# A graph and transformer kernel: the product of W and a with 128 columns, and another order in the head

### Which function is being tuned?

```
h = relu(layernorm(x))                    # x: 64 x 128 x 256
# graph layer
h  = h @ W                                # W: 256 x 256
s1, s2 = h @ a[:256], h @ a[256:]         # a: 512 x 1
e  = leaky_relu(s1[:, :, None] + s2[:, None, :]) * adj
x  = x + elu(softmax(e) @ h + beta * h)
# attention layer, 8 heads
h  = relu(layernorm(x))
o  = softmax(masked(q k^T * scale)) v     # q, k, v = h @ w_qkv, masked by adj
o  = o @ w_proj + b_proj
x  = x + o + layernorm(o) * gamma + ln_beta
```

### What was edited?

The tile `a_t` grows from four columns to two blocks of 128 columns, of which VectorE clears all and ScalarE then writes two each; the product of W and a streams 128 columns per block and its copy reads two of each. W is transposed and copied ahead of a. The spread of beta goes to bank 5 and behind the first graph product, and TensorE's wait for the diagonal is dropped. Calls of filling products are added, lengthened or moved.

```diff
-        a_t = sb("a_t", [P, 2 * C])
+        a_t = sb("a_t", [P, C, P])
-        WT, WA, BETA = (1, 2), 0, 3
+        WT, WA, BETA = (1, 2), 0, 5
@@ wa_product
-                        mm = pe.matmul(banks[:, WA, 8 + 2 * c:10 + 2 * c], wt[:, f, c * P:(c + 1) * P],
-                                       a_t[:, :].rearrange("p (k f) -> p f k", f=C)[:, f, :], start=(f == 0), stop=(f == C - 1))
+                        mm = pe.matmul(banks[:, WA, P + c * P:P + (c + 1) * P], wt[:, f, c * P:(c + 1) * P], a_t[:, f, :],
+                                       start=(f == 0), stop=(f == C - 1))
@@ order of TensorE
             keep_warm(7, 14)
-            a_turn()
             w_turn(0)
             w_turn(1)
+            a_turn()
             keep_warm(7, 2)
             wa_product()
             z0_turn(0, 1)
             z0_turn(1, 1)
+            keep_warm(7, 3)
+            gat_product(0)
             beta_spread_product()
-            gat_product(0)
-            pe.wait_ge(beta_ready, 1)
             gat_product(1)
             s2_turn(0)
-            keep_warm(7, 4)
+            keep_warm(7, 5)
             s2_turn(1)
+            keep_warm(7, 2)
             pe.wait_ge(e0_ready, 1)
             z0_turn(2, 2)
-            keep_warm(7, 6)
+            keep_warm(7, 7)
             gat_product(2)
...
             s2_turn(4)
-            keep_warm(7, 2)
+            keep_warm(7, 4)
             pe.wait_ge(x1_ready, 2)
             z0_turn(6, 2)
             s2_turn(5)
-            keep_warm(7, 5)
+            keep_warm(7, 6)
             gat_product(6)
...
             s2_turn(6)
+            keep_warm(7, 2)
             z1_turn(0)
             s2_turn(7)
             pe.wait_ge(e0_ready, 7)
             att0(2, 2)
-            keep_warm(7, 3)
             p0_turn(4, 2)
@@ ScalarE
-                act.activation(a_t[:, :], banks[:, WA, 0:2 * C], ACT.Copy).then_inc(a_t_ready, 1)
+                act.wait_ge(a_t_cleared, 1)
+                act.activation(a_t[:, :, 0:2], banks[:, WA, 0:2 * C].rearrange("p (k f) -> p f k", f=C), ACT.Copy).then_inc(a_t_ready, 1)
...
-                act.activation(wx[:, :, D:DS], banks[:, WA, 8:8 + 2 * C].rearrange("p (c k) -> p c k", k=2), ACT.Copy).then_inc(wx_ready, 1)
+                act.activation(wx[:, :, D:DS], banks[:, WA, P:P + C * P].rearrange("p (c k) -> p c k", k=P)[:, :, 0:2], ACT.Copy).then_inc(wx_ready, 1)
...
-            a_t_copy()
             wt_copy(0)
             wt_copy(1)
+            a_t_copy()
             wa_copy()
@@ VectorE
             dve.memset(warm[:, :], 0.0).then_inc(warm_ready, 1)
+            dve.memset(a_t[:, :, :], 0.0).then_inc(a_t_cleared, 1)
```

More of the change, by code:

```diff
@@ L146, in gat_transformer @@
         warm_ready, ident_cleared, ident_ready, const_ready = sem("warm_ready"), sem("ident_cleared"), sem("ident_ready"), sem("const_ready")
-        bias_cleared, ones_ready = sem("bias_cleared"), sem("ones_ready")
+        bias_cleared, ones_ready, a_t_cleared = sem("bias_cleared"), sem("ones_ready"), sem("a_t_cleared")
         pick_steps, pick_ready = sem("pick_steps"), sem("pick_ready")
```

### What did one profiled run look like?

One profiled execution on the slowest core, in us unless ns is written; L12 is line 12 of the kernel. 1 busy time (PEld: TensorE's weight loads), 2 busy tenths in 40 slices (PEclk: granted clock), 3 DMA queues, 4 the chain that ended last, 5 costly groups with the idle time before them and its releaser, 6 DMA issues.

```text
span 79.7 us, 2112 instructions; the slowest of 8 cores (76.4 to 79.8 us)
## 1 busy us (share of the span) xinstructions
PE 73.0 (92%) x657; PEld 61.4 (77%) x657; DVE 59.2 (74%) x278; ACT 56.6 (71%) x209; POOL 53.6 (67%) x104
## 2 busy tenths in 40 slices
PE   4999999999999999999998999999999999999700
PEld 3669676786777698889997998899989988877400
DVE  0035732875992799999997698799979998596990
ACT  1440422699837716455999999999999999999510
POOL 5433299069999409996399957253999969939700
PEclk9999999999999999999999999999999999999996
DMA  0989983000000000000000000000020100120131
GB/s 7 230 191 239 257 284 134 9 0 0 0 8 8 0 4 0 0 0 8 0 0 0 0 0 0 12 0 0 0 70 8 66 0 0 62 78 0 66 134 67
DMA packets 3545, 3.87 MB, mean 49 GB/s; under 512 B 328, under 2 KB 3278, under 8 KB 3534
## 3 DMA queue, kind: packets, MB, share of 16 engines
q1 hardware_dynamic: 3246, 3.48, 15.7%
q10 hardware_dynamic: 288, 0.26, 1.0%
HBM read 2.69 MB, written 1.05 MB: 47 GB/s over the span
## 4 chain that ended last, share of the span: by engine, by line
PE 59%; DVE 16%; issue 8%; POOL 7%; ACT 5%; DVEq 0%; ACTq 0%; POOLq 0%
PE banks L398 10%; PE banks L345 9%; PE banks L441 9%; PE banks L422 5%; PE banks L447 5%; PE banks L311 5%; PE banks L388 4%; DVE p L903 4%; POOL wq_lo L1165 3%; PE banks L290 2%; PE banks L336 2%; DVE x L870 2%; ACT p L642 2%; PE banks L302 2%; DVE exp_h L865 2%
## 5 line engine op out<-in xcount | busy, mean ns | idle before, releaser
L675 ACT ACTIVATE p<-p,neg_max 128x128 f32<-128x128 f32 x64 | 25.0, 410 | 0.0
L903 DVE CUSTOM_DVE_ANT_0 p<-banks,mask_pos 128x128 f32<-128x128 f32 x64 | 14.2, 284 | 1.8 <-PE banks L388 1.8
L1206 POOL TENSOR_TENSOR p<-p,inv_sum 128x512 f32<-128x512 f32 x12 | 12.3, 1042 | 3.3 <-DVE inv_sum L925 3.3
L675 ACT ACTIVATION_READ_ACCUMULATOR p<-p,neg_max 128x1 f32 x64 | 13.5, 210 | 0.0
L311 PE MATMUL banks<-wx,h 128*128 128x258 f32 x32 | 9.8, 460 | 0.2
L345 PE MATMUL banks<-h_hi,wq_lo 128*128 128x256 f32 x32 | 9.7, 305 | 0.2 <-DVE h_lo L875 0.2
L1175 POOL TENSOR_TENSOR rstd<-var_eps,minus_half 128x1 f32<-128x1 f32 (+1 forms) x15 | 9.4, 628 | 0.6
L345 PE MATMUL banks<-h_lo,wq_hi 128*128 128x256 f32 x32 | 9.0, 282 | 0.0
L345 PE MATMUL banks<-h_hi,wq_hi 128*128 128x256 f32 x32 | 9.0, 282 | 0.0
L1195 POOL TENSOR_TENSOR xs<-x,lnb 128x256 f32<-128x256 f32 x8 | 5.7, 730 | 4.8 <-DVE x L870 4.8
L1171 POOL TENSOR_TENSOR var_eps<-moments,eps 128x1 f32<-128x1 f32 (+1 forms) x15 | 3.4, 230 | 8.1 <-DVE moments L824 8.0
(11 more groups left out here) (101 smaller groups left out, 191.6 us busy)
## 6 DMA issues: line engine op xcount, KB each, us to landing
out_dram<-exp_h SPq DMA_DIRECT2D x8, 128.0 KB, 1.7
xs<-in_x_dram SPq DMA_DIRECT2D x3, 256.0 KB, 6.4
wq<-in_L_gnn_w_qkv_dram SPq DMA_DIRECT2D x1, 768.0 KB, 9.4
wp<-in_L_gnn_w_proj_dram SPq DMA_DIRECT2D x1, 256.0 KB, 8.8
wx<-in_L_gnn_W_dram ACTq DMA_DIRECT2D x1, 128.0 KB, 2.5
wx<-in_L_gnn_W_dram SPq DMA_DIRECT2D x1, 128.0 KB, 2.9
xs<-in_x_dram ACTq DMA_DIRECT2D x1, 128.0 KB, 3.2
xs<-in_x_dram SPq DMA_DIRECT2D x1, 128.0 KB, 4.3
```

What stands on the lines that cost most here:

```text
L675: ins = act.activation(part, part, ACT.Exp, bias=neg_max[g][:, b, j, r:r + 1], scale=-1.0, accum_out=sums[g][:, b, j, r:r + 1])
L903: ins = dve.tensor_tensor_reduce(p[u % NBUF][:, j * HC + r, :], banks[:, S[u][r], S_COL[u] + j * N:S_COL[u] + (j + 1) * N], mask_pos[:, :] ...
L1206: pool.tensor_tensor(half, half, inv_sum[g][:, b, part, :].unsqueeze(2).broadcast_to([P, HC, N]), ALU.mult).then_inc(p_normed, 1)
```

### How fast was the old version?

| what | value |
|---|---|
| time, median of 3 runs | 81.98 us (81.59 to 82.15) |
| the profiled execution, its own time | 81.62 us |
| its span, first to last instruction of the slowest core | 79.8 us |
| spans of cores 0 to 7 | 79.7, 76.8, 79.8, 79.7, 76.4, 77.3, 78.7, 78.3 us |
| busy: TensorE matmul / weight load | 73.0 / 61.4 us |
| busy: VectorE / ScalarE / GpSimd | 59.2 / 56.6 / 53.6 us |
| chain of waits: TensorE / VectorE / issue / GpSimd / ScalarE | 59 / 16 / 8 / 7 / 5% |

### Faster or slower?

Faster: a run takes 3.1% less time than it did.

| | before | after |
|---|---|---|
| time, median of 4 runs | 81.93 us (81.59 to 82.15) | 79.34 us (79.11 to 79.39) |
| ratio, 95% interval | | 0.9691 (0.9654 to 0.9729) |
| the profiled execution, its own time | 81.62 us | 79.33 us |
| shortest and longest core of it | 76.4 and 79.8 us | 76.7 and 77.5 us |

The account below looks back on a forecast made before the run. The head was taken as bound by TensorE and its clock level. If all cores end like core 1, 3.0 us come off 79.8, less 0.3, about 79.3; a place near that, 79.6 us, was taken, range 78.7 to 81.3.

Parts of the forecast that it names:

- The clock, read from durations: Head, product of W and a and first graph products: core 2 takes twice core 1's time, so runs at 1.2 GHz.
- The loss is carried to the end: Head to end of kernel: a clock loss in the head stays nearly whole; cores end 3.0 us apart.
- the prediction's sum for this case, 79.3 us: Whole kernel: every core high from the product on, all ending like core 1; 3.0 us gained of 79.8, less 0.3.
- The 0.3 us of costs: Taken off the 3.0 us gain; the listed costs include 0.1 us for the wider product and 0.2 for filling products.
- The product grows by 0.1 us: Product of W and a at the high clock level: streaming 128 columns instead of two adds 0.1 us.
- The copy of a behind those of W puts 0.2 us in front of the product: Ahead of the product: perhaps 0.2 us later, about given back as beta's spread leaves the first graph product's path.
- The filling products cost 0.2 us: Additional filling products on TensorE: they lie mostly in waits, with 0.2 us allowed for them.
- Half comes back if the slowest core begins the product low (80.6 us): Product of W and a: slowest core begins low, rises right after; about half the loss returns, 80.6 us.
- The way to the other side (82.5 us): Core 2 stays low as long, wide product costs 2.2 us instead of 1.87, fillers delay it: 82.5; slower 0.06.

### Why was the prediction right?

The prediction was 79.6 us (78.7 to 81.3), and 79.34 us was measured. The main cause of the gain is the width of the product of W and a. With two columns some cores stayed at the low level of the clock (1.2 GHz) far beyond that product, and others fell back to it behind the product. With 128 columns every core of two profiled executions had reached the high level (2.4 GHz) by the end of that product and was still there in the graph products. With the width as the only part changed the kernel took 79.31 us (ratio 0.9657, 0.9598 to 0.9715), and the changed kernel with two columns again took 83.41 us (80.63 to 83.46). No core of the eight executions with 128 columns was above 77.9 us, against 159 of 240 cores above 78 us before. Other things that come with the wide product, the larger cleared tile and the place of its result, are not the cause: they were there with 32 columns too, which took 81.65 us.

- **The clock, read from durations.** The prediction said that cores of one program differ because some are at the low level (1.2 GHz) in the head, although the recorded clock of one reads 0.991. This held: before, the two first graph products took 3.81 us on a late core and 2.01 us on one in time; after, they took 2.28 us (2 times 1.14) on every core. It named staying low and falling back together. They are two cases: three cores of the profiled execution before rose late and two fell, and by the mean clocks of 30 further executions about 114 of the 159 bad cores fell and 45 rose late.
- **The loss is carried to the end.** It said that the 3.0 us between the cores come back nearly whole. The slowest core went from 79.8 to 77.5 us, that is 2.3 us. The term was mis-sized: it took core 1 of before (76.8 us) as the place where all cores would end. After, core 2 starts the first transposes at 7.16 us, since VectorE had waited for x. The chain of waits of after, core 2:

```profile
1.57 4.54 DMA xs<-in_x_dram
...
6.13 0.44 DVE stats L811
```

  With the clock up, the head of the slowest core is bound by the load of x, which landed at 6.11 us; the best core of before ended at 76.4 us, and the best after at 76.7.

  That the prediction's sum for this case, 79.3 us, came within 0.1 us is in part luck. Its gain of 3.0 us was 0.7 too large by the profiled executions. The 0.3 us of costs that it took off did not show, and the profiled execution of before (81.62 us) was itself 0.3 us below the median of before.
- **The product grows by 0.1 us.** At the high level it took 1.05 us with two columns and 1.13 us with 128. Right.
- **The copy of a behind those of W puts 0.2 us in front of the product.** Wrong in sign. On core 2 the product starts at 5.70 us after and started at 5.93 us before, since the transposes of W no longer stand behind that of a (4.01 us against 4.34 us). On the eight cores it starts at 5.26 to 5.70 us after and at 5.92 to 6.08 us before. The start also hangs on when W lands: with the order alone it was 5.56 to 6.12 us.
- **The filling products cost 0.2 us.** Right in kind, but small for the narrow product: alone they made the kernel 0.4% slower by the ratio (82.37 against 81.88 us in medians). Beside the wide product nothing is to be seen of them and the order together (79.34 us with both, 79.31 us without).
- **Half comes back if the slowest core begins the product low (80.6 us).** The case occurred on one core, but not its price. Core 7 of the profiled execution after began the product low, rose inside it (1.64 us instead of 1.13), and ended at 77.3 us.
- **The way to the other side (82.5 us).** The prediction's worst case was a core that stays low as long as before through the wide product, with the filling products delaying it too. The wide product did not stay low on any core. With the narrow product, the new order and the filling products, the latest cores did end at 81.5 to 81.7 us, and the median time was 83.41 us. There the profiled late core rose at about 17 us instead of 13 us, which the prediction did not foresee; with the new order alone three late cores rose near 16.5 us.

The prediction gave no reason why order and filling products should be without gain, only their small price. The runs show it: 82.58 us (81.54 to 82.93) with the order alone, 82.37 us with the filling products alone, before 81.88 us.

What the runs do not settle is what the clock counts in this stretch. With eight filling products between the narrow ones the kernel took 82.62 us, and with 24 of them 82.66 us. With 24 no core had a mean clock below 0.98, and the one late core that was profiled rose in the filling products that start at 9.41 us, where late cores of before rose at about 13 us; but 12 of 32 cores ended some 2 us behind the others. With eight filling products in one block behind the narrow product no core had a mean clock below 0.98 either, and 5 of 32 were above 78 us, against 159 of 240 before. So filling products beside the narrow product seem to take away the falls, but not the late rises, and one late core sets the time. With 32 columns instead of 2 it was 81.65 us. All of this fits a clock that follows how densely columns stream, with the narrow product at 5.93 us already too thin for some cores before the first filling product comes. That reading was formed after the runs and wasn't tried, for instance with filling products ahead of the first narrow product. It is also open whether zeros in bf16 count as much as f32 data.

The Trainium skill ("TensorE: Matmul & The Clock Gate", section "What's actually happening") says that the monitor behind the clock runs freely and does not reset when a kernel starts, so that the point of the rise varies. By that rule the trace agrees: on cores 2 and 4 of before the same product started at 5.93 us and took 1.87 us (low) and 1.05 us (high). The same page (section "HAM oscillation — how this bites in real kernels") puts falls down to long idle gaps. The measurement differs here: a core of before fell with no gap of TensorE above 0.64 us behind the narrow product, another with none above 0.20 us, and a core with 128 columns kept its clock over a gap of 1.60 us.

### What carries over to other kernels?

Where the cores of one program on equal data end far apart, compare the durations of the same instructions across the cores before anything else; a mean clock near 1.00 is no proof of the high level. The product with two columns was bound by its weight loads (0.97 of its 1.05 us), and TensorE was at the low level on some cores from it on, though the profile shows it busy without a break from 6 to 8 us on core 2. Here streaming 128 columns instead of two, the others zeros whose results nobody reads, cost 0.1 us and was worth 2.6 us. The time is a maximum over cores, so a remedy is judged by whether it takes the last bad core away. Eight filling products behind the narrow product left only 5 of 32 cores bad, and the median was still 82.54 us, since the cores that are hit pay double for each filling product (0.21 us against 0.11).

### What did the runs show of the hardware that was not expected?

- A small share of bad cores does not mean a short time: 159 of 240 cores above 78 us gave 81.9 us, and 5 of 32 gave a median of 82.54 us, because the five were hit harder (up to 82.2 us).
- The records show no low level before a core's first rise: 1.00 where the durations doubled. They show a later fall as 0.50.
- With 24 filling products between the narrow ones the spans took two values, 78.3 to 78.9 and 80.5 to 80.9 us, with nothing between. In the profiled execution the core of the upper group rose at about 9.6 us, the others by about 6 us.
- The moment of a late rise moved with the work ahead of it, but not always forward: about 13 us before, about 9.8 us on three of four late cores with eight filling products between the narrow ones, and near 16.5 us with the new order alone.
